# Second graph layer: H's two parts turned by TensorE with a unit matrix and added in the bank, two banks for the turning and two for the aggregate, rows normalised by ScalarE

## The chip, the cores and the metric

The kernel runs on one core of one Trainium2 chip. The metric is the device time of one execution in microseconds (us), and lower is better. Engines are named as the profile names them: PE is TensorE's matmul (PEld its weight load), DVE is VectorE, ACT is ScalarE, POOL is GpSimd, SP is SyncE.

## What is computed

Four graph networks run one after the other on 64 samples of 128 nodes with 128 features. After each of them the result is added to the running state and every row (one node of one sample) is normalised. The part that matters here is the second network with the normalisation in front of it:

```python
# x = layernorm(x + h), h the result of the first network, per row of 128
A_norm = A + jnp.eye(n, dtype=A.dtype)
deg = jnp.sum(A_norm, axis=0) + jnp.sum(A_norm, axis=1) - jnp.diagonal(A_norm)
dinv = jax.lax.rsqrt(deg)
A_hat = A_norm * dinv[:, None] * dinv[None, :]
agg = jnp.einsum('nm,bmd->bnd', A_hat, features)
x = agg.reshape(-1, d)
h = jax.nn.relu(_batchnorm(x @ W1.T + b1, g1, be1))     # 128 -> 256
out = h @ W2.T + b2                                     # 256 -> 128
out = _batchnorm(out, g2, be2)                          # over all 64*128 rows
```

The row normalisation is `(x - m) / sqrt(v + 1e-5)` over the 128 features. The batch normalisation takes mean and variance over all 8192 rows, so the first half of the network must be finished before the second half can begin.

## The kernel before

The samples are worked on in NG = 16 groups of GB = 4. One group is a tile of 128 x 512 (nodes by four times 128 features, or features by four times 128 nodes). The state `X` (128 x 64 x 128) stays in SBUF. The first network leaves its result in `H`, features by nodes, as two parts whose sum is the value: `HI`, rounded to the type fp32r, and `LO`, the rest. Within a group of H the four samples are interleaved, so a sample is read with a stride of four.

`l1_first` does the first half: add and normalise, aggregate with `m.ahat`, multiply with W1 (two matmuls, 128 to 2 x 128), and collect the statistics of the batch normalisation. `l1_second` does the second half: ScalarE's Relu with scale and bias of the batch normalisation, W2, statistics again. Each is a block of its own: all engines meet ahead of it and behind it. In each block every engine has its own program, and a group passes from engine to engine by semaphores. In `l1_first` the programs are written in slots: slot i works on group i-1, i-2 and so on, step by step (`live(i, behind)` says that group i-behind is at that step). Nothing reorders them; each engine takes its instructions in the order written, so an instruction that waits holds back all that stand behind it on its engine.

A group's way through `l1_first` before the change, with the lines of the profile:

- POOL adds H's two parts into `c_hsum` (L824).
- PE turns the sum by four transposes into PSUM bank 1 (L909). There is this one bank, so the next group's transposes wait until DVE has read it.
- DVE adds the bank to X (L740) and takes `bn_stats` of each of the four samples (L744), which gives mean and variance of the even and of the odd elements apart.
- POOL joins the halves by seven small operations of 128 x 4 (`group_stats`, L752 to L761) into mean and variance.
- ACT takes the square root (L881), DVE the reciprocal (L842), and then normalises the four samples by four `tensor_scalar` of 128 x 128 (L846).
- PE aggregates: four products with `ahat` (L117) into bank 0. ACT copies them to `c_agg` (L872). PE multiplies with W1's two tiles (L902) into a pair of banks (2 and 3, or 4 and 5). ACT adds the bias and writes `pre1` (L876). DVE takes `bn_stats` of the two tiles of 128 x 512 (L852).

DVE's order in one slot is: add and count group i-2, reciprocal and four normalisations of group i-3, two `bn_stats` of group i-5. At the end `batch_coef` (L776 to L782) is called once for each tile: DVE joins the statistics, ACT takes a square root, and DVE makes scale and shift.

In `l1_second` ACT makes two Relu tiles per group (L940), PE waits for both and then does two matmuls (L970), DVE adds the bias (L951) and at once takes `bn_stats` (L954); `batch_coef` follows once.

`gather_rows` and `root_rows` are helpers that the third network (`l2`) uses already: DVE joins a sample's statistics by four `bn_aggr` (L980), POOL adds the epsilon (L988) and raises to the power -0.5 (L990). There DVE also computes `below` = -mean/std (L1286), and ACT normalises a sample by one activation with scale and bias (L1193).

## Time and profile before

| | |
|---|---|
| median of 3 runs | 865.84 us (864.63 to 866.37) |
| the profiled execution | 865.93 us, of which 863.8 us is the span from first to last instruction |
| PE busy | 766.4 us, 89% of the span |
| DVE busy | 539.2 us, 62% |
| ACT busy | 447.7 us, 52% |
| POOL busy | 237.7 us, 28% |
| `l1_first` | from about 349 us to 424.4 us |
| `l1_second` | from 424.9 us to 460.6 us |

The time beside the span, 865.93 - 863.8 = 2.1 us, lies ahead of the first and behind the last instruction. Over the whole program PE is the busiest engine, but the change touches only the stretch from 349 to 461 us, and the shares of the whole span say little about it: this stretch has to be read by itself, by its windows and in order of time. A busy share of PE counts records that overlap one another, so the distance from one matmul to the next says more than the length of one. A matmul in plain f32 leaves two records in the trace; one in fp32r and a transpose leave one.

### The profile page before, as it was taken

Reading aid. Unit: us, or ns where it says so; the run is one execution under the profiler, and the core shown is the slowest. Engines: PE = TensorE matmul, PEld = TensorE weight load, DVE = VectorE, ACT = ScalarE, POOL = GpSimd, SP = SyncE. Lnnn points to the kernel's source line nnn. Section 1 sums busy time; section 2 is a strip of 40 time slices with the busy share of each in tenths; the row PEclk is TensorE's granted clock in tenths of the full one; section 3 lists DMA queues with packets and bytes.
Section 4 is the critical chain, followed back from the end, with each engine's and each line's share of the span. In section 5 each row is a group of like instructions: output and inputs, shape, how many; then the busy total and the mean of one; then the engine's idle time right before and its main releaser. Section 6 shows DMA issues by size and latency. Waiting matters only on the chain. (4 is left out here: it accounts for less than half of the span.)

```text
span 863.8 us, 12631 instructions
## 1 busy us (share of the span) xinstructions
PE 766.4 (89%) x4589; PEld 645.2 (75%) x4589; DVE 539.2 (62%) x1304; ACT 447.7 (52%) x784; POOL 237.7 (28%) x459
## 2 busy tenths in 40 slices
PE   2999988999999998588695899979699999999994
PEld 2899766889998887455233777879589999999893
DVE  4466697777777677699586778678422434333333
ACT  1233886666666565355583677245544344443431
POOL 1023363221110010766004676133202121211212
PEclk9999999999999999699896999989899999999998
DMA  4321700000000000000000000000000000000001
GB/s 153 98 74 38 223 0 1 1 0 2 1 1 1 0 1 1 0 1 1 1 0 1 1 1 2 1 1 2 1 1 1 25 14 25 13 25 19 19 25 38
DMA packets 14653, 17.54 MB, mean 20 GB/s; under 512 B 1152, under 2 KB 10112, under 8 KB 14464
## 3 DMA queue, kind: packets, MB, share of 16 engines
q1 hardware_dynamic: 14592, 16.74, 6.4%
q8 instruction: 37, 0.61, 0.3%
q14 instruction: 24, 0.20, 0.1%
HBM read 12.54 MB, written 4.19 MB: 19 GB/s over the span
## 5 line engine op out<-in xcount | busy, mean ns | idle before, releaser
L686 ACT ACTIVATE gates<-ps,lbias 128x512 f32<-128x512 f32 (+1 forms) x252 | 146.1, 638 | 19.5 <-PE ps L111 13.6
L628 POOL TENSOR_TENSOR H<-hf,H 128x512 fp32r<-128x512 f32 (+1 forms) x36 | 55.3, 1537 | 205.2 <-DVE H L706 205.2
L109 PE MATMUL ps<-H,lstm 128*128 128x512 f32 (+1 forms) x252 | 94.8, 376 | 7.5 <-ACT gates L686 5.3
L111 PE MATMUL ps<-H,lstm 128*128 128x512 f32 (+1 forms) x252 | 93.8, 372 | 0.0
L1408 ACT ACTIVATE f_h<-ps 128x512 f32<-128x512 f32 x96 | 57.5, 599 | 69.7 <-PE ps L111 66.2
L110 PE MATMUL ps<-H,lstm 128*128 128x512 f32 (+1 forms) x252 | 93.5, 371 | 0.0
L699 DVE TENSOR_TENSOR hf<-gates,tanc 128x512 f32<-128x512 f32 (+1 forms) x72 | 59.9, 832 | 38.8 <-ACT tanc L675 31.1
L130 DVE TENSOR_TENSOR f_a<-ps,f_a 128x512 fp32r<-128x512 f32 x32 | 22.1, 692 | 94.7 <-ACT f_a L123 94.7
L675 ACT ACTIVATE tanc<-cell 128x512 f32<-128x512 f32 (+1 forms) x72 | 42.1, 585 | 59.0 <-DVE cell L732 55.6
L109 PEld LDWEIGHTS ps<-H,lstm 128*128 128x128 f32 x252 | 48.2, 191 | 18.9 <-ACT gates L686 6.5
L1364 PE MATMUL ps<-whole,f_h 128*128 128x128 f32 x512 | 59.9, 275 | 0.7 <-ACT f_h L1408 0.7
L1364 PEld LDWEIGHTS ps<-whole,f_h 128*128 128x128 f32 x512 | 58.4, 192 | 1.1 <-ACT f_h L1408 1.1
L109 PE MATMUL ps<-hs,lstm 128*128 128x512 f32 (+1 forms) x144 | 52.1, 362 | 2.3 <-DVE hs L709 2.3
L111 PEld LDWEIGHTS ps<-H,lstm 128*128 128x128 f32 x252 | 48.0, 191 | 7.7
L110 PEld LDWEIGHTS ps<-H,lstm 128*128 128x128 f32 x252 | 48.3, 192 | 7.2
L752 POOL TENSOR_TENSOR f_ln<-f_stats 128x4 f32<-128x4 f32 x16 | 3.5, 216 | 181.5 <-DVE f_stats L744 181.5
L109 PE MATMUL ps<-f_a,late 128*128 128x512 f32 x128 | 52.1, 407 | 0.5 <-DVE f_a L130 0.5
L111 PE MATMUL ps<-hs,lstm 128*128 128x512 f32 (+1 forms) x144 | 51.6, 358 | 0.0
L110 PE MATMUL ps<-hs,lstm 128*128 128x512 f32 (+1 forms) x144 | 51.5, 357 | 0.0
L111 PE MATMUL ps<-f_a,late 128*128 128x512 f32 x128 | 50.7, 396 | 0.0
L110 PE MATMUL ps<-f_a,late 128*128 128x512 f32 x128 | 50.6, 395 | 0.0
L970 PE MATMUL ps<-c_hid,whole 128*128 128x512 f32 x64 | 30.8, 644 | 7.2 <-ACT c_hid L940 7.2
(228 smaller groups left out, 1868.6 us busy)
## 6 DMA issues: line engine op xcount, KB each, us to landing
xt<-in_xt SPq DMA_DIRECT2D x16, 256.0 KB, 2.7
out<-f_res SPq DMA_DIRECT2D x16, 256.0 KB, 2.3
lraw<-in_lstm_w SPq DMA_DIRECT2D x1, 2048.0 KB, 9.3
late_raw<-in_late_w SPq DMA_DIRECT2D x1, 768.0 KB, 4.3
whole<-in_whole_w SPq DMA_DIRECT2D x1, 576.0 KB, 4.2
gnn<-in_gnn_w SPq DMA_DIRECT2D x1, 192.0 KB, 2.3
row_i<-in_src SPq DMA_DIRECT2D x1, 128.0 KB, 3.5
row_i<-in_dst SPq DMA_DIRECT2D x1, 128.0 KB, 3.7
```

Source lines behind the costliest of these rows:

```text
L109: nc.tensor.matmul(out, wh, xh, start=start, stop=False)
L110: nc.tensor.matmul(out, wh, xl, start=False, stop=False)
L111: return nc.tensor.matmul(out, wl, xh, start=False, stop=stop)
L130: return nc.vector.tensor_tensor(out, psum, f32(hi), ALU.subtract)
L628: nc.gpsimd.tensor_tensor(lo_, cols(c, hf[:, c.q, 0:c.n]), f32(hi_), ALU.subtract).then_inc(H_done, 1)
L675: nc.scalar.activation(tanc[:, c.q, 0:c.n], cell[:, c.q, 0:c.n], ACT.Tanh).then_inc(tanh_done, 1)
L686: nc.scalar.activation(gates[:, c.q, g, 0:c.n], ps[:, 4 * c.q + g, 0:c.n], ACT.Tanh if g == 2 else ACT.Sigmoid, bias=m.lbias[:, col:col + ...
L699: nc.vector.tensor_tensor(hf[:, q, 0:c.n], gates[:, q, 3, 0:c.n], tanc[:, q, 0:c.n], ALU.mult).then_inc(h_raw, 1)
L752: nc.gpsimd.tensor_tensor(mean_, S[:, g, :, 1], S[:, g, :, 4], ALU.add)
L970: last = nc.tensor.matmul(ps[:, q, :], whole(m, "L1W2", t), hid[:, q, t, :], start=t == 0, stop=t == 1)
L1364: last = nc.tensor.matmul(ob, h2[:, t, c], whole(m, "L3W3", t), start=t == 0, stop=t == 3)
L1408: nc.scalar.activation(BUF[s][:, k, :], ps[:, BANK[s][k], :], ACT.Relu).then_inc(hi[s], 1)
```

## The change

In `l1_first`:

- POOL's sum is gone. PE turns a group by eight matmuls in the place of four transposes: for each sample HI times `c_unit` and then LO times `c_unit`, added up in the bank. `c_unit` is the unit matrix in fp32r, 128 x 128, which POOL copies once at the start.
- The turned group goes to bank 1 or bank 6 by turns, the aggregate to bank 0 or bank 7.
- The rows' statistics go the way of `l2`: four `bn_aggr` on DVE, then epsilon and power -0.5 on POOL; `group_stats`, ACT's square root and DVE's reciprocal are gone.
- DVE computes `below` (128 x 4). ACT normalises three of the four samples, DVE the fourth.
- The orders change. DVE's slot now begins with `below` and the normalisation of group i-3, then adds group i-2, takes one `bn_stats` of group i-5, the four of group i-2 and the `bn_aggr`, and the other one of group i-5. PE's slot is: turn group i-1, W1 for group i-4, aggregate group i-3.

In both halves `batch_coef` takes its root by POOL's power in the place of DVE's reciprocal and ACT's square root; in `l1_first` it is called once for both tiles. In `l1_second` each W2 matmul waits for its own Relu tile only, and DVE takes the `bn_stats` of a group behind the bias of the next.

The core of the diff; of `l1_first` and `l1_second` only the lines that come in stand here with what is around them, those that go out are in the code above:

```diff
@@ batch_coef @@
-def batch_coef(nc, v, act_wait, chain, stats, gamma, beta, scale, shift, tmp, rec_sem, root_sem):
-
-    chain(nc.vector.bn_aggr(tmp[:, 0:2], stats))
-    chain(nc.vector.tensor_scalar(tmp[:, 2:3], tmp[:, 1:2], EPS_NORM, None, ALU.add))
-    nc.vector.reciprocal(tmp[:, 3:4], tmp[:, 2:3]).then_inc(rec_sem, 1)
-    v.wait_ge(root_sem, act_wait)
-    chain(nc.vector.tensor_tensor(scale, gamma, tmp[:, 4:5], ALU.mult))
-    chain(nc.vector.tensor_tensor(tmp[:, 5:6], tmp[:, 0:1], scale, ALU.mult))
-    chain(nc.vector.tensor_tensor(shift, beta, tmp[:, 5:6], ALU.subtract))
+def batch_coef(nc, v, pool_root, chain, stats, gamma, beta, scale, shift, mv, tmp, spread):
+
+    for t, s in enumerate(stats):
+        last = chain(nc.vector.bn_aggr(mv[:, t, :], s), wait=t == len(stats) - 1)
+    nc.vector.tensor_scalar(tmp[:, 0, :], mv[:, :, 1], EPS_NORM, None, ALU.add).then_inc(spread, 1)
+    v.wait_ge(pool_root, 1)
+    chain(nc.vector.tensor_tensor(scale, gamma, tmp[:, 1, :], ALU.mult))
+    chain(nc.vector.tensor_tensor(tmp[:, 2, :], mv[:, :, 0], scale, ALU.mult))
+    chain(nc.vector.tensor_tensor(shift, beta, tmp[:, 2, :], ALU.subtract))
@@ l1_first @@
+        ON_ACT = GB - 1
+        TURN, AGG = (1, 6), (0, 7)
...
+                nc.gpsimd.memset(power[:, :], -0.5).then_inc(made, 1)
+                nc.gpsimd.tensor_copy(unit[:, :], m.ident[:, :]).then_inc(made, 1)
+                pool.wait_ge(made, 2)
+                def slot(i, parity):
                     if live(i, 2):
+                        root_rows(nc, pool, mv, power, i - 2, gathered, guarded, ready)
                 slots(DEPTH, slot)
+                pool.wait_ge(spread, 1)
+                nc.gpsimd.tensor_tensor(tmp[:, 1, :], tmp[:, 0, :], power[:, 0:2], ALU.pow).then_inc(root, 1)
             @block.vector
             def _(v):
+                def judge(g, t):
+                    v.wait_ge(kept, 2 * g + t + 1)
+                    nc.vector.bn_stats(st1[:, t, g, :], pre1[:, t, g, :]).then_inc(judged, 1)
+                def slot(i, parity):
+                    if live(i, 3):
+                        g = i - 3
+                        c = slice(g * GB, (g + 1) * GB)
+                        v.wait_ge(ready, g + 1)
+                        nc.vector.scalar_tensor_tensor(out=below[:, c], in0=mv[:, c, 0], scalar=-1.0, in1=mv[:, c, 1],
+                                                       op0=ALU.mult, op1=ALU.mult).then_inc(shifted, 1)
+                        for b in range(ON_ACT, GB):
+                            x, n = group4(X[:, g, :])[b], g * GB + b
+                            nc.vector.tensor_scalar(x, x, mv[:, n, 0:1], mv[:, n, 1:2], ALU.subtract,
+                                                    ALU.mult).then_inc(normed_v, 1)
                     if live(i, 2):
+                        g = i - 2
+                        v.wait_ge(turned, g + 1)
+                        nc.vector.tensor_tensor(X[:, g, :], ps[:, TURN[g % 2], :], X[:, g, :], ALU.add).then_inc(added, 1)
                     if live(i, 5):
+                        judge(i - 5, 0)
+                    if live(i, 2):
+                        v.wait_ge(added, g + 1)
+                        for b, x in enumerate(group4(X[:, g, :])):
+                            last = nc.vector.bn_stats(stats[:, g * GB + b, :], x)
+                        last.then_inc(counted, 1)
+                        gather_rows(nc, v, mv, stats, g, counted, gathered)
+                    if live(i, 5):
+                        judge(i - 5, 1)
                 slots(DEPTH, slot)
                 v.wait_ge(judged, 2 * NG)
+                batch_coef(nc, v, root, Chain(v, chs), [st1[:, t, :, :].rearrange("p g s -> p (g s)") for t in range(2)],
+                           m.vec[:, V_G1:V_G1 + 2], m.vec[:, V_BE1:V_BE1 + 2], m.bn1[:, 0, :], m.bn1[:, 1, :], mv1, tmp, spread)
             @block.scalar
             def _(act):
+                def slot(i, parity):
                     if live(i, 4):
+                        g = i - 4
+                        act.wait_ge(agged, g + 1)
+                        wait(act, wide, 2 * (g - 1))
+                        nc.scalar.activation(agg[:, g % 2, :], ps[:, AGG[g % 2], :], ACT.Copy).then_inc(copied, 1)
+                    if live(i, 3):
+                        g = i - 3
+                        act.wait_ge(shifted, g + 1)
+                        for b in range(ON_ACT):
+                            x, n = group4(X[:, g, :])[b], g * GB + b
+                            last = nc.scalar.activation(x, x, ACT.Identity, bias=below[:, n:n + 1], scale=mv[:, n, 1:2])
+                        last.then_inc(normed, 1)
+                    if live(i, 4):
+                        g = i - 4
                         for t in range(2):
+                            act.wait_ge(wide, 2 * g + t + 1)
+                            nc.scalar.activation(pre1[:, t, g, :], ps[:, 2 * (g % 2) + 2 + t, :], ACT.Identity,
                                                  bias=m.vec[:, V_B1 + t:V_B1 + t + 1]).then_inc(kept, 1)
+                slots(DEPTH - 1, slot)
             @block.tensor
             def _(pe):
                 def slot(i, parity):
+                    if live(i, 1):
+                        g = i - 1
+                        if g == 0:
+                            pe.wait_ge(made, 2)
+                        wait(pe, added, g - 1)
+                        for b, o in enumerate(group4(ps[:, TURN[g % 2], :])):
+                            nc.tensor.matmul(o, H[:, HI, g, b::GB], unit[:, :], start=True, stop=False)
+                            last = nc.tensor.matmul(o, H[:, LO, g, b::GB], unit[:, :], start=False, stop=True)
+                        last.then_inc(turned, 1)
                     if live(i, 4):
+                        g = i - 4
+                        pe.wait_ge(copied, g + 1)
+                        wait(pe, kept, 2 * (g - 1))
                         for t in range(2):
+                            nc.tensor.matmul(ps[:, 2 * (g % 2) + 2 + t, :], whole(m, "L1W1", t), agg[:, g % 2, :],
                                              start=True, stop=True).then_inc(wide, 1)
+                    if live(i, 3):
+                        g = i - 3
+                        pe.wait_ge(normed, g + 1)
+                        pe.wait_ge(normed_v, (GB - ON_ACT) * (g + 1))
+                        wait(pe, copied, g - 1)
+                        mm_each(nc, ps[:, AGG[g % 2], :], X[:, g, :], m.ahat[:, :]).then_inc(agged, 1)
+                slots(DEPTH - 1, slot)
@@ l1_second @@
+                nc.gpsimd.memset(power[:, :], -0.5).then_inc(made2, 1)
+                pool.wait_ge(made2, 1)
+                pool.wait_ge(spread2, 1)
+                nc.gpsimd.tensor_tensor(tmp[:, 1, :], tmp[:, 0, :], power[:, :], ALU.pow).then_inc(root2, 1)
             @block.scalar
             def _(act):
+                for i in range(NG):
+                    for t in range(2):
                         wait(act, prod, i - 1)
+                        nc.scalar.activation(hid[:, i % 2, t, :], pre1[:, t, i, :], ACT.Relu, bias=m.bn1[:, 1, t:t + 1],
+                                             scale=m.bn1[:, 0, t:t + 1]).then_inc(relu, 1)
             @block.vector
             def _(v):
+                def count(g):
+                    v.wait_ge(kept2, g + 1)
+                    nc.vector.bn_stats(st2[:, g, :], pre2[:, g, :]).then_inc(counted2, 1)
+                for g in range(NG):
+                    v.wait_ge(prod, g + 1)
+                    nc.vector.tensor_scalar(pre2[:, g, :], ps[:, g % 2, :], m.vec[:, V_B2:V_B2 + 1],
+                                            None, ALU.add).then_inc(kept2, 1)
+                    if g:
+                        count(g - 1)
+                count(NG - 1)
                 v.wait_ge(counted2, NG)
+                batch_coef(nc, v, root2, Chain(v, chs2), [st2[:, :, :].rearrange("p g s -> p (g s)")],
                            m.vec[:, V_G2:V_G2 + 1], m.vec[:, V_BE2:V_BE2 + 1], m.bn2[:, 0:1], m.bn2[:, 1:2],
+                           mv2, tmp, spread2)
             @block.tensor
             def _(pe):
+                for i in range(NG):
+                    wait(pe, kept2, i - 1)
+                    for t in range(2):
+                        pe.wait_ge(relu, 2 * i + t + 1)
+                        last = nc.tensor.matmul(ps[:, i % 2, :], whole(m, "L1W2", t), hid[:, i % 2, t, :], start=t == 0,
+                                                stop=t == 1)
+                    last.then_inc(prod, 1)
```

`root_rows`, which `l1_first` now calls, is not changed by the diff:

```python
    pool.wait_ge(gathered, g + 1)
    var = mv[:, g * GB:(g + 1) * GB, 1]
    nc.gpsimd.tensor_scalar(var, var, EPS_NORM, None, ALU.add).then_inc(guarded, 1)
    pool.wait_ge(guarded, g + 1)
    nc.gpsimd.tensor_tensor(var, var, power[:, :], ALU.pow).then_inc(ready, 1)
```

The order of DVE's instructions in the middle of `l1_first`, one slot of before (`c_st` is the statistics of `pre1`, `c_stats` that of the rows):

```order
L740 TENSOR_TENSOR X<-ps,X 128x512 [waits c1_turned]
L744 BN_STATS c_stats<-X 128x6 [waits c1_added]
L744 BN_STATS c_stats<-X 128x6 x3
L842 RECIPROCAL c_ln<-c_ln 128x4 [waits c1_rooted]
L846 TENSOR_SCALAR X<-X,c_ln 128x128 [waits c1_ready]
L846 TENSOR_SCALAR X<-X,c_ln 128x128 x3
L852 BN_STATS c_st<-pre 128x6 [waits c1_kept] x2
```

The same place with the change, from a group's `bn_stats` to the next one's (`c_mv` is mean and variance, then mean and 1/std, of a row):

```order
L856 BN_STATS c_stats<-X 128x6 [waits c1_added]
L856 BN_STATS c_stats<-X 128x6 x3
L992 BN_AGGR c_mv<-c_stats 128x2 [waits c1_counted]
L992 BN_AGGR c_mv<-c_stats 128x2 x3
L834 BN_STATS c_st<-pre 128x6 [waits c1_kept]
L841 SCALAR_TENSOR_TENSOR c_below<-c_mv 128x4 [waits c1_ready]
L845 TENSOR_SCALAR X<-X,c_mv 128x128
L850 TENSOR_TENSOR X<-ps,X 128x512 [waits c1_turned]
L834 BN_STATS c_st<-pre 128x6 [waits c1_kept]
L856 BN_STATS c_stats<-X 128x6 [waits c1_added]
```

Before, a group's normalisation stands behind the counting of the next group. Now it stands behind one `bn_stats` (L834) only, and the instruction that waits for POOL's root (L841) stands ahead of all of the next group's work.

PE's instructions in the middle of `l1_first`, one slot of before:

```order
L117 MATMUL ps<-ahat,X 128x128 [waits c1_copied,c1_normed]
L117 MATMUL ps<-ahat,X 128x128 x3
L902 MATMUL ps<-c_agg,whole 128x512 [waits c1_kept,c1_copied]
L902 MATMUL ps<-c_agg,whole 128x512
L909 MATMUL ps<-ident,c_hsum 128x128 [waits c1_added,c1_summed]
L909 MATMUL ps<-ident,c_hsum 128x128 x3
```

And with the change:

```order
L900 MATMUL ps<-c_unit,H 128x128 [waits c1_added]
L901 MATMUL ps<-c_unit,H 128x128
L900 MATMUL ps<-c_unit,H 128x128
L901 MATMUL ps<-c_unit,H 128x128
L900 MATMUL ps<-c_unit,H 128x128
L901 MATMUL ps<-c_unit,H 128x128
L900 MATMUL ps<-c_unit,H 128x128
L901 MATMUL ps<-c_unit,H 128x128
L909 MATMUL ps<-c_agg,whole 128x512 [waits c1_kept,c1_copied]
L909 MATMUL ps<-c_agg,whole 128x512
L117 MATMUL ps<-ahat,X 128x128 [waits c1_copied,c1_normed_v,c1_normed]
L117 MATMUL ps<-ahat,X 128x128 x3
```

Four transposes have become eight matmuls, and the turning now stands between a group's aggregate and its W1 product, where ACT's copy of the aggregate runs.

## Rows read from the trace of the kernel before

**Rows 1.** Busy time by stretch (us); behind PEclk stand DMA share and GB/s.

```profile
core 0: us, PE busy (x) PEld busy (x) DVE busy (x) ACT busy (x) POOL busy (x), PEclk, DMA share, GB/s
...
365.00:400.00 35.00, 29.76 (x144) 19.49 (x142) 34.20 (x109) 19.69 (x37) 24.51 (x70) 1.00 0.00 1
350.00:357.00 7.00, 3.33 (x12) 2.18 (x12) 3.19 (x11) 1.58 (x2) 5.83 (x14) 0.50 0.00 0
```

**Rows 2.** DVE in order of time, one slot: start us, duration us, line, operation.

```profile
388.14 1.28 DVE L852 BATCH_NORM_STATS2 c_st<-pre 128x6 f32<-128x512 f32 x2
389.34 0.68 DVE L740 TENSOR_TENSOR X<-ps,X 128x512 f32<-128x512 f32 x1
390.05 0.87 DVE L744 BATCH_NORM_STATS2 c_stats<-X 128x6 f32<-128x128 f32 x4
390.83 0.16 DVE L842 RECIPROCAL c_ln<-c_ln 128x4 f32<-128x4 f32 x1
391.04 1.11 DVE L846 TENSOR_SCALAR X<-X,c_ln 128x128 f32<-128x128 f32 x4
392.07 0.68 DVE L852 BATCH_NORM_STATS2 c_st<-pre 128x6 f32<-128x512 f32 x1
```

**Rows 3.** The third network's last group, all engines in order of time.

```profile
617.59 0.38 DVE L980 BATCH_NORM_AGGREGATE mv<-e_stats 128x2 f32<-128x6 f32 x4
...
618.05 2.07 ACT L1193 ACTIVATE X<-X,e_below,mv 128x128 f32<-128x128 f32 x5 [0.27 <-DVE e_below L1286]
618.06 0.23 POOL L988 TENSOR_SCALAR mv<-mv 128x4 f32<-128x4 f32 x1 [2.29 <-DVE mv L980]
618.37 1.03 POOL L990 TENSOR_TENSOR mv<-mv,d_power 128x4 f32<-128x4 f32 x1
619.43 0.16 DVE L1286 SCALAR_TENSOR_TENSOR e_below<-mv 128x4 f32<-128x4 f32 x1 [1.41 <-POOL mv L990]
```

**Rows 4.** Line 990's instructions: duration in ns min/median/max, first and last start.

```profile
L990 POOL TENSOR_TENSOR d_mv<-d_mv,d_power x16: 1037/1039/1048, 465.6 to 532.8; 128x4 f32<-128x4 f32 x16
```

**Rows 5.** One slot of PE, and ACT's copy in it, in order of time.

```profile
384.36 1.16 PE L117 MATMUL ps<-ahat,X 128*128 128x128 f32 x8 [0.57 <-DVE X L846]
...
385.36 1.88 PE L902 MATMUL ps<-c_agg,whole 128*128 128x512 f32 x4
...
385.73 0.58 ACT L872 ACTIVATE c_agg<-ps 128x512 f32<-128x512 f32 x1
...
387.07 0.63 PE L909 MATMUL ps<-ident,c_hsum 128*128 128x128 f32 x4
```

**Rows 6.** Start of the stage: POOL's sums and PE's first transposes.

```profile
349.05 3.90 POOL L824 TENSOR_TENSOR c_hsum<-H 128x512 f32<-128x512 f32 x3
350.37 0.73 PEld L909 LDWEIGHTS ps<-ident,c_hsum 128*128 128x128 f32 x4 [7.84 <-POOL c_hsum L824]
350.37 1.13 PE L909 MATMUL ps<-ident,c_hsum 128*128 128x128 f32 x4 [7.42 <-POOL c_hsum L824]
```

**Rows 7.** fp32r matmuls of the third network, each with weights of its own.

```profile
502.34 0.28 PE L110 MATMUL ps<-late,d_xt 128*128 128x256 f32 x1
502.45 0.28 PE L111 MATMUL ps<-late,d_xt 128*128 128x256 f32 x1
```

**Rows 8.** End of the first half, DVE: the coefficients of the batch normalisation.

```profile
420.77 0.59 DVE L776 BATCH_NORM_AGGREGATE c_tmp<-c_st 128x2 f32<-128x96 f32 x1
421.40 0.15 DVE L777 TENSOR_SCALAR c_tmp<-c_tmp 128x1 f32<-128x1 f32 x1
...
422.02 0.16 DVE L780 TENSOR_TENSOR bn<-vec,c_tmp 128x1 f32<-128x1 f32 x1 [0.27 <-ACT c_tmp L886]
...
424.23 0.16 DVE L782 TENSOR_TENSOR bn<-vec,c_tmp 128x1 f32<-128x1 f32 x1
```

**Rows 9.** The second half: first Relus, first and last group on DVE.

```profile
424.92 2.93 ACT L940 ACTIVATE c_hid<-pre,bn 128x512 f32<-128x512 f32 x4 [1.10 <-PEq L815]
...
430.31 0.75 DVE L951 TENSOR_SCALAR pre<-ps,vec 128x512 f32<-128x512 f32 x1 [5.92 <-PE ps L970]
...
457.27 0.75 DVE L951 TENSOR_SCALAR pre<-ps,vec 128x512 f32<-128x512 f32 x1 [0.34 <-PE ps L970]
```

More of the change, by code:

```diff
@@ L883, in _ @@
-                slots(DEPTH, slot)
-                for t in range(2):
-                    act.wait_ge(rec, t + 1)
-                    nc.scalar.activation(tmp[:, t, 4:5], tmp[:, t, 3:4], ACT.Sqrt).then_inc(root, 1)
+                slots(DEPTH - 1, slot)
             @block.tensor
@@ L955, in _ @@
-                slots(1, slot)
+                def count(g):
[7 more added lines that the diff above has]
+                        count(g - 1)
@@ L962, in _ @@
             def _(pe):
-                def slot(i, parity):
-                    if live(i, 1):
-                        q = (parity + 1) % 2
-                        pe.wait_ge(relu, 2 * i)
-                        wait(pe, kept2, i - 2)
-                        for t in range(2):
-                            last = nc.tensor.matmul(ps[:, q, :], whole(m, "L1W2", t), hid[:, q, t, :], start=t == 0,
-                                                    stop=t == 1)
-                        last.then_inc(prod, 1)
```

102 lines of the change are left out of this document (17 added, 85 removed).

## The prediction

> **What bounds the kernel now.** The change touches one stretch of the program, so I read the windows of that stretch first. In 35 us from the middle of the first half DVE is busy for 34.20 us, PE for 29.76, POOL for 24.51, ACT for 19.69, and the granted clock is 1.00, TensorE's upper level [rows 1]. DVE in order of time says the same: one slot runs from 388.14 to 392.07 us, 3.93 us, and no row in it carries an idle time [rows 2]. PE in the same slot waits 0.57 us, and for DVE's normalisation [rows 5]. So the first half runs at DVE's pace: two `bn_stats` of 512 (1.20 us from start to start), the add (0.71), four `bn_stats` of 128 (0.78), the reciprocal (0.21), four normalisations (1.03). The second half is nearly at PE's pace: a group every (457.27 - 430.31) / 15 = 1.80 us [rows 9], while W1's product, which has the same shapes as W2's, takes 385.36 to 387.07 = 1.71 us [rows 5].
>
> **What DVE is relieved of.** Per slot the reciprocal (0.21) and three of four normalisations (0.77, 0.26 each) go, 0.98 us in all; `below` (0.13 to 0.16 alone, about 0.07 behind other work, an estimate between 0.05 and 0.16) and four `bn_aggr` (0.38) come [rows 2, 3]. Four `bn_aggr` must also wait until the last `bn_stats` is written, 0.87 + 0.04 = 0.91 us from start to start in the place of 0.78. By DVE's work alone a slot would be 0.07 + 0.26 + 0.64 + 0.60 + 0.91 + 0.38 + 0.60 = 3.46 us. (0.64 is the add with a `bn_stats` behind it that need not wait for it, between the 0.60 and the 0.68 of the rows.)
>
> **Where the slot gets a new wait.** DVE's work is no longer what counts, because its instructions now stand in a ring with POOL. DVE aggregates group g, takes one `bn_stats`, and the next instruction is `below` of the same group g, which waits for POOL's epsilon and power. Everything of group g+1 is queued behind it. The end of the third network shows this ring bare, with the same instructions: `bn_aggr` starts at 617.59, POOL's epsilon at 618.06, the power at 618.37 for 1.03 us, and DVE's `below` at 619.43, after 1.41 us in which DVE had nothing else [rows 3]. From the start of `bn_aggr` to the start of `below` that is 1.84 us. The power costs 1037 to 1048 ns in all 16 of its uses in one group of rows [rows 4]; nothing suggests that it will be shorter here. Only one `bn_stats` (0.60) lies beside the wait of 1.41. Before, POOL's seven small operations and ACT's root had the whole counting of a slot to hide behind.
> The ring of one slot is then: `bn_aggr` to `below` 1.84, `below` 0.07, one normalisation 0.26, add 0.64, `bn_stats` of `pre1` 0.60, four `bn_stats` until `bn_aggr` 0.91: together **4.32 us**, against 3.93. The first three slots have no `pre1` yet: 1.84 + 0.07 + 0.26 + 0.71 + 0.91 = 3.79 us.
>
> **Do the other engines keep up with 4.32?** PE per slot: aggregate 1.00 and W1 1.71 [rows 5], and the turning. Four transposes take 0.63 with the first one's latency of some 0.28 in it, so 0.12 from one to the next [rows 5]; fp32r matmuls of 256 columns, each with its own weights, stand 0.11 apart [rows 7]. An fp32r matmul of 128 columns isn't in the trace. From below, half of 0.11 bounds it; from above a plain f32 matmul of that width: eight records, four matmuls, in 1.00 us, 0.25 each [rows 5]. I take 0.12, as in the nearest type and in the transposes of the nearest width: eight cost 0.94 us, and PE's slot is 3.65 us.
> The Trainium skill, "TensorE: Matmul & The Clock Gate", section "LDWEIGHTS (loading the stationary operand)", gives a weight load as columns over 1.2 GHz, 107 ns for 128. By that rule the weight load sets the distance and the turning costs 0.86 us, where my row gives 0.94; no ring but PE's would change, and the sum stands.
> Counted from `below` of a group: ACT's three normalisations end at about 1.45 (five take 2.07, so 0.41 each [rows 3]), PE aggregates at 1.5, ACT copies from 2.9 to 3.45 (1.37 from aggregate to copy, 0.58 for the copy [rows 5]), PE turns meanwhile, W1 runs until 5.2, and the next aggregate is wanted at 4.32 + 1.5 = 5.8. That leaves 0.6 us of slack. ACT has 0.58 + 1.24 + 1.4 = 3.2 us per slot (1.4 for the two bias tiles, an estimate from the copy, which is as large). The two turning banks take away a wait that isn't last now: 0.57 us of PE's idle time is DVE's normalisation, not the bank. They are worth nothing in the steady slot. POOL's sum of 1.3 us per group [rows 6] is off the path too, as POOL is.
>
> **The sum for the first half.** POOL starts at 349.05 [rows 6]. Clearing `power` and copying the unit matrix may cost between 0.1 and the 1.3 us of one of the three sums there; it is a quarter of a sum in columns, I take 0.6, so PE starts at 349.65. There the clock is at 0.50, the lower level of 1.2 GHz [rows 1], and four transposes take 1.13 [rows 6], so eight take 2.0 and the first add is at 351.7 (before: 350.37 + 1.13 = 351.5). Three short slots of 3.79 and twelve of 4.32 lead to the last add: 351.7 + 11.4 + 51.8 = 414.9. Then 0.64 + 0.60 + 0.91 + 1.84 = 3.99 to the last `below`, 418.9. Behind it: `below` 0.16, ACT 1.25, hand-over 0.05, aggregate to copy 1.37, copy 0.58, hand-over 0.05, W1 1.88, bias 0.7, last `bn_stats` 0.75 with its hand-over: 6.8 us, to 425.7. Before, this point is the start of `bn_aggr` at 420.77 [rows 8]. **+4.9 us.**
>
> **The coefficients.** Before: 420.77 to 424.23 + 0.16 = 3.62 us for two rounds, 1.81 each, of which 0.63 is up to the epsilon, 0.62 from there to the product with gamma, and 0.56 the rest [rows 8]. With the change there is one round: 0.59 + 0.63, epsilon 0.15, over to POOL and back 0.09 + 1.03 + 0.03 [rows 3], and 0.56 = 3.1 us. **-0.5 us.** If the power on 128 x 2 were much shorter than on 128 x 4 this would be up to 0.8 us less.
>
> **The second half.** PE starts after one Relu instead of two, 0.7 us earlier (four take 2.93 [rows 9]). Each later group gets PE's own 1.71 instead of 1.80: 15 x 0.09 = 1.3 us, if all of the difference is the wait for the second Relu; none of it at worst. At the end DVE does the `bn_stats` of group 14 behind the bias of group 15, so one more of them, 0.6 us, lies behind the last product, and POOL's 1.15 takes the place of 0.62 - 0.18 = 0.44 for reciprocal and root: +0.7. Together -0.7 - 1.3 + 0.6 + 0.7: **-0.7 us**, between -0.7 and +0.6.
> Sum: 4.9 - 0.5 - 0.7 = +3.7 us. The profiled execution took 865.93 us, 0.09 above the median of the runs; the forecast is 865.93 + 3.7 = **869.6 us**.
>
> **The rivals.** First, *PE becomes the bound*: the 128-wide fp32r matmul costs what plain f32 does. At 0.25 us eight take 2.0, and PE's slot is 1.00 + 1.71 + 2.0 = 4.71 us; it passes the ring from 0.20 us a matmul on. The twelve slots then cost 0.39 more each, 4.7 us, and the first turning, at half the clock, 2.0 us more: 869.6 + 6.7 = 876.3 us. For it speaks that no row shows this form; against it that fp32r is a quarter of f32's price in wide products. Chance 0.17.
> Second, *faster*: the root comes back in time, and the relief of DVE shows. The way from `bn_aggr` to `below` would have to be 1.84 - 0.67 = 1.17 us, for then PE's 3.65 is the slot: 12 x 0.67 + 3 x 0.14 = 8.5 us less, 861.1 us. It decides at 1.84 - 0.39 = 1.45, where the slot is 3.93 again. Against it stand all of the power's rows, which leave no room. Chance 0.06.
> Third, *no difference*: the ring closes in about 4.15 us, because DVE's operations overlap more closely than I took from rows in which they had to wait; 12 x 0.17 = 2 us less, 867.6 us or below. Chance 0.10.
> The forecast with its neighbours up to about 874 us has 0.67.
>
> **How the numbers follow.** A measurement of this kernel tells about 0.2%, 1.7 us, from no change. The forecast, PE's bound and what lies between are slower: 0.84. The range reaches up to the first rival, 876.5, and down to 866.8, so that most of the third is in it; it leaves out the faster case and a part of the third.
>
> **What would show it.** In the profile after: `below` (L841) with 0.7 to 0.9 us of DVE's idle time ahead of it, released by POOL's power, in about 15 slots; a distance of 4.3 us between adds; DVE's busy share in the stage down from 98% to some 80%; no idle time of PE that the turning banks release. The rows of L900 and L901 give the price of the turning: 0.12 us apart or more than 0.2. I'd be wrong if POOL's power were short, if the adds stood 3.7 us apart, or if PE had no idle time between its slots.

## The result, and the profile after

| | before | with the change |
|---|---|---|
| median of the runs compared here | 866.11 us (864.63 to 867.42) | 875.03 us (873.48 to 876.00) |
| ratio, with its 95% interval | | 1.0102 (1.0079 to 1.0125) |
| the profiled execution | 865.93 us, span 863.8 | 873.48 us, span 871.4 |
| PE busy | 766.4 us | 784.6 us |
| DVE busy | 539.2 us | 529.3 us |
| POOL busy | 237.7 us | 215.1 us |

The change makes the kernel 1.0% slower. The time lies in the range, and the sign is the forecast's. The cost is not: +8.9 us between the medians and +7.55 us between the profiled executions, where +3.7 was forecast. 875.03 us lies 5.4 us above the forecast and 1.3 below the first rival, in the part of the range that reaches up to that rival. The profiled execution is the fastest of the four, so the stages below explain 7.6 of the 8.9 us.

The windows of the kernel after, in the three stretches that [rows 1] show of before (columns: stretch, length, busy time of PE, PEld, DVE, ACT, POOL with their counts, granted clock, DMA share, GB/s):

```profile
350.00:357.00 7.00, 5.63 (x24) 5.44 (x24) 3.36 (x14) 1.25 (x3) 1.30 (x2) 0.50 0.00 0
362.00:366.00 4.00, 4.00 (x12) 2.48 (x11) 2.79 (x13) 1.37 (x2) 1.06 (x2) 0.50 0.01 2
365.00:400.00 35.00, 35.00 (x157) 27.82 (x156) 26.02 (x101) 23.71 (x47) 10.10 (x16) 0.98 0.00 0
```

In the steady stretch DVE has fallen from 34.20 to 26.02 busy microseconds and POOL from 24.51 to 10.10, as intended. PE has gone from 29.76 to 35.00 of 35: it has no gap left. Whether it is now the bound, and not the ring of DVE and POOL, is what e2 and e12 below decide. One slot of the kernel after in order of time, PE and PEld first (start us, duration us, engine, line, operation, out<-in, count, idle time before it in brackets):

```profile
388.09 0.31 PEld L900 LDWEIGHTS ps<-c_unit,H 128*128 128x128 f32 x1
388.11 0.42 PE L900 MATMUL ps<-c_unit,H 128*128 128x128 f32 x1
388.30 0.33 PEld L901 LDWEIGHTS ps<-c_unit,H 128*128 128x128 f32 x1
388.37 0.40 PE L901 MATMUL ps<-c_unit,H 128*128 128x128 f32 x1
388.53 0.33 PEld L900 LDWEIGHTS ps<-c_unit,H 128*128 128x128 f32 x1
388.61 0.39 PE L900 MATMUL ps<-c_unit,H 128*128 128x128 f32 x1
...
390.01 1.93 PE L909 MATMUL ps<-c_agg,whole 128*128 128x512 f32 x4
391.78 1.05 PE L117 MATMUL ps<-ahat,X 128*128 128x128 f32 x8
...
392.59 0.42 PE L900 MATMUL ps<-c_unit,H 128*128 128x128 f32 x1
```

The turning runs from 388.11 to 390.01, 1.90 us for eight products, which follow each other every 0.234 us. W1 takes 1.77 and the aggregate 0.81: together 4.48 us. DVE and POOL in the same slot of the kernel after, with the ACT row that matters (`pre`, the biased product of W1):

```profile
386.24 0.16 DVE L841 SCALAR_TENSOR_TENSOR c_below<-c_mv 128x4 f32<-128x4 f32 x1 [0.88 <-POOL c_mv L1002]
386.32 0.34 DVE L845 TENSOR_SCALAR X<-X,c_mv 128x128 f32<-128x128 f32 x1
386.57 0.69 DVE L850 TENSOR_TENSOR X<-ps,X 128x512 f32<-128x512 f32 x1
386.65 0.69 ACT L886 ACTIVATE pre<-ps,vec 128x512 f32<-128x512 f32 x1 [0.98 <-PE ps L909]
387.37 0.69 DVE L834 BATCH_NORM_STATS2 c_st<-pre 128x6 f32<-128x512 f32 x1
387.98 0.86 DVE L856 BATCH_NORM_STATS2 c_stats<-X 128x6 f32<-128x128 f32 x4
388.87 0.38 DVE L992 BATCH_NORM_AGGREGATE c_mv<-c_stats 128x2 f32<-128x6 f32 x4
389.16 0.66 DVE L834 BATCH_NORM_STATS2 c_st<-pre 128x6 f32<-128x512 f32 x1
389.34 0.23 POOL L1000 TENSOR_SCALAR c_mv<-c_mv 128x4 f32<-128x4 f32 x1 [3.13 <-DVE c_mv L992]
389.65 1.04 POOL L1002 TENSOR_TENSOR c_mv<-c_mv,c_power 128x4 f32<-128x4 f32 x1
390.72 0.16 DVE L841 SCALAR_TENSOR_TENSOR c_below<-c_mv 128x4 f32<-128x4 f32 x1 [0.90 <-POOL c_mv L1002]
391.06 0.69 DVE L850 TENSOR_TENSOR X<-ps,X 128x512 f32<-128x512 f32 x1
```

The ring is there as it was drawn: `bn_aggr` 388.87 to `below` 390.72 is 1.85 us (forecast 1.84), the power takes 1.04, DVE waits 0.88 to 0.90 us for it in the thirteen slots from 367.45 on (1.47 to 1.60 in the first three, which have no `bn_stats` of `pre1` beside the wait). Only its period is longer than its parts: the add starts at 386.57 and the `bn_stats` of `pre1` 0.80 later, where 0.60 is its own distance. That `bn_stats` waits for ACT's `pre` (386.65 + 0.69 = 387.34), and ACT had waited 0.98 us for PE's W1. So PE reaches into the ring by 0.2 us per slot and sets the distance between adds, 391.06 - 386.57 = 4.49 and 4.46 in turn.

**Where the time went**, stage by stage in the two profiled executions:

| stage | before | after | difference | forecast |
|---|---|---|---|---|
| the first network, up to POOL's or PE's start | | | +0.4, a difference between runs | 0 |
| first half, to the first of `batch_coef` | 420.77 | 430.95 | +10.2 with the 0.4 in it, +9.8 without | +4.9 |
| coefficients | 3.62 | 2.60 | -1.0 | -0.5 |
| second half with its coefficients | 36.19 | 34.65 | -1.54 | -0.7 |
| sum | | | +7.6 | +3.7 |

The ends of the first half and the coefficients, kernel after:

```profile
417.90 0.68 DVE L850 TENSOR_TENSOR X<-ps,X 128x512 f32<-128x512 f32 x1
...
430.95 1.03 DVE L777 BATCH_NORM_AGGREGATE c_mv<-c_st 128x2 f32<-128x96 f32 x2
432.02 0.17 DVE L778 TENSOR_SCALAR c_tmp<-c_mv 128x2 f32<-128x2 f32 x1
432.27 0.70 POOL L828 TENSOR_TENSOR c_tmp<-c_tmp,c_power 128x2 f32<-128x2 f32 x1 [10.29 <-DVE c_tmp L778]
...
434.08 2.93 ACT L955 ACTIVATE c_hid<-pre,bn 128x512 f32<-128x512 f32 x4 [3.89 <-PEq L816]
438.41 0.75 DVE L966 TENSOR_SCALAR pre<-ps,vec 128x512 f32<-128x512 f32 x1 [4.85 <-PE ps L983]
...
467.07 0.55 POOL L947 TENSOR_TENSOR c_tmp<-c_tmp,c_power 128x1 f32<-128x1 f32 x1 [32.91 <-DVE c_tmp L778]
```

The first half misses by 4.9 us, and its adds divide that. The first is at 351.93 (forecast 351.7) and the fourth at 363.52 (363.1). From there to the sixteenth at 417.90 it is 54.4 us and not 51.8: +2.6. The tail behind the last add is 13.05 us and not 10.8: +2.25, since PE is behind by then and has its backlog to finish. One of the twelve slots, 367.84 to 373.16, is 5.32 us long; ahead of it the window 362 to 366 shows the clock at 0.50, the level of 1.2 GHz, while PE has no gap. In the kernel before the same window shows 0.99.

### The profile page after: what moved, and what is told of

It reads as the page before. It is cut to its first block and busy times, and to the rows that moved or that the text cites. A ratio compares the mean times of both kernels' runs of the same rounds, so it can differ in the third digit from the quotient of the medians.

```text
span 871.4 us, 12599 instructions
## 1 busy us (share of the span) xinstructions
PE 784.6 (90%) x4653; PEld 668.1 (77%) x4653; DVE 529.3 (61%) x1313; ACT 461.0 (53%) x812; POOL 215.1 (25%) x367
## 5 line engine op out<-in xcount | busy, mean ns | idle before, releaser
L123 ACT ACTIVATE f_s<-ps 128x512 fp32r<-128x512 f32 x16 | 9.6, 597 | 48.6 <-PE ps L1376 48.6
```

## The experiments

The theory after the result: **the weight load of the turning is what costs**. It reads H with a stride of four elements, takes 0.33 us in place of 0.19, and sets PE's slot at 4.48 us. The rivals: the ring of DVE and POOL; the fp32r type in narrow products; the width; the bank; the second half. All edits are made to the kernel with the change unless it is said otherwise. Medians and intervals are each against the runs of the kernel before that were made beside them. Four of the kernels (e5, e7, e10, e12) turn other rows than the reference's and so give wrong results: they price instructions, and none of them could take the place of the kernel. e5, e6, e7 and e11 were run once each.

| run | median | ratio (95%) | distance between adds |
|---|---|---|---|
| the change | 875.03 | 1.0102 (1.0079 to 1.0125) | 4.47 |
| e1 the old turning | 882.04 | 1.0190 (1.0172 to 1.0208) | 5.34 |
| e2 `below` late | 875.02 | 1.0110 (1.0092 to 1.0127) | 4.47 |
| e3 both | 866.26 | 1.0001 (0.9991 to 1.0011) | 3.83 |
| e4 second half alone | 866.24 | 1.0007 (0.9997 to 1.0017) | 3.92 |
| e8 one turning bank | 874.93 | 1.0108 (1.0085 to 1.0131) | 4.47 |
| e12 weights in a row | 870.13 | 1.0047 (1.0030 to 1.0064) | 4.27 |
| e10 weights in a row, reordered | 862.43 | 0.9956 (0.9941 to 0.9971) | 3.56 |
| e9 old turning, reordered | 862.28 | 0.9950 (0.9934 to 0.9966) | 3.56 |

### e1: the old turning back

```
-    nc.tensor.matmul(o, H[:, HI, g, b::GB], unit[:, :], start=True, stop=False)
-    last = nc.tensor.matmul(o, H[:, LO, g, b::GB], unit[:, :], start=False, stop=True)
+    last = nc.tensor.transpose(o, hsum[:, g % 2, b::GB], m.ident[:, :])    # hsum: POOL's sum, L826
```

> The changed kernel with the turning of before: POOL adds H's two parts (1.3 us a group) and PE does four transposes, everything else as changed, two banks each included. Theory A (PE is the bound of the changed kernel, because an fp32r matmul with H's strided samples as weights costs 0.234 us, and DVE's ring with POOL's power at about 4.3 us comes next): PE falls to about 3.0 us a slot, the distance between adds falls from 4.5 to 4.3 us and no further, the start and the end of the half get shorter by some 2 to 3 us, the time is 869 to 871 us. Theory B (the ring with POOL alone is the bound, PE's full row is only what fits into it): nothing but the start changes, 873 to 875 us. Theory C (the turning is the whole loss): 3.9 us or less a slot and at most 864 us.

It came out slower still, 882.04 us, with a slot of 5.34: none of the three theories allowed for that. PE is no longer the bound; what became longer is a DVE instruction of 128 x 4. The same stretch in the trace of e1:

```profile
379.85 1.04 POOL L1004 TENSOR_TENSOR c_mv<-c_mv,c_power 128x4 f32<-128x4 f32 x1
380.86 1.26 POOL L826 TENSOR_TENSOR c_hsum<-H 128x512 f32<-128x512 f32 x1
380.93 1.22 DVE L845 SCALAR_TENSOR_TENSOR c_below<-c_mv 128x4 f32<-128x4 f32 x1 [0.90 <-POOL c_mv L1004]
382.07 0.33 DVE L849 TENSOR_SCALAR X<-X,c_mv 128x128 f32<-128x128 f32 x1
...
389.72 0.56 PEld L903 LDWEIGHTS ps<-ident,c_hsum 128*128 128x128 f32 x4
...
389.83 0.64 PE L903 MATMUL ps<-ident,c_hsum 128*128 128x128 f32 x4
```

POOL goes from the power straight into the sum for a later group, DVE's `below` is released by the power at the same moment, and it ends when the sum ends: 1.22 us in place of 0.16. That is 1.06 us more in the ring: 4.27 (e12, below) + 1.06 = 5.33. The same run shows it without the sum: in its last two slots POOL has none left, `below` takes 0.17 and 0.16 us, and the adds stand 4.27 apart. So the time of this run cannot price the turning, but the last two rows can: the four transposes read `c_hsum` with the same stride of four and take 0.64 us, as in [rows 5]. The time shows that POOL's sum, which I had called off the path, is on it as soon as it meets `below`. That the change drops the sum is worth this much in the order that it chose.
The Trainium skill, "GPSIMD Engine Reference", section "8. Key points", says that GpSimd shares its SBUF interfaces with VectorE and contends with VectorE instructions that read two SBUF inputs or run in a two-port mode. `below` has two SBUF inputs (mean and 1/std), and the trace agrees, with 1.22 us; e11 below takes one of them away.

### e2 and e3: `below` behind the next `bn_aggr`

```
+    ... add, bn_stats x4 and bn_aggr of group i-2, between them bn_stats of pre1
     if live(i, 3):
         v.wait_ge(ready, g + 1)
         ... below and the one normalisation of group i-3
-    ... add, bn_stats x4 and bn_aggr of group i-2
```

> The changed kernel with one move in DVE's slot: below and the normalisation of group i-3 stand behind the bn_aggr of group i-2 instead of at the slot's head, so POOL's power has nearly a whole slot. The turning stays. Theory A: DVE's 0.9 us of waiting for POOL goes, but PE's 4.47 us a slot stays, so the distance between adds stays at 4.4 to 4.5 us and the time at 873 to 876 us. Theory B (the ring with POOL is the bound): 3.7 us or less a slot and 862 to 865 us.

> Both edits together, the old turning and the later normalisation. Theory A: neither PE (3.0 us) nor the ring binds, DVE's own work does, 3.5 us a slot; 15 slots x 1.0 us less than the changed kernel and a shorter start: 856 to 861 us, below both kernels. Theory B: as the later normalisation alone, 862 to 865 us. If a third wait stands behind the two (ACT's chain of copy, three normalisations and two bias tiles, 3.2 us of work): 3.9 us or more a slot and 863 to 867 us.

e2 breaks the ring: POOL's power of a group has a whole slot to come back. The time stays where it is, 875.02 us, and the slot at 4.47, as theory A had it. The window of e2, and under it DVE's wait in the order of time:

```profile
365.00:400.00 35.00, 35.00 (x157) 27.35 (x157) 26.66 (x100) 25.29 (x48) 10.67 (x16) 1.00 0.00 0
```

```profile
381.53 0.69 DVE L834 BATCH_NORM_STATS2 c_st<-pre 128x6 f32<-128x512 f32 x1 [0.94 <-ACT pre L886]
```

DVE waits as long as before, 0.94 us, but for ACT's `pre`, which is PE's lateness. So the ring is not what binds in the changed kernel. With the old turning as well (e3) the slot falls to 3.83 and the time to 866.26, level with the kernel before. There `below` stands at 383.39 and POOL's sums at 381.13 and 384.96, so they don't meet, and `below` takes 0.13. The 856 to 861 us of theory A are missed; the third wait behind the two is there, DVE waiting for ACT's `pre`:

```profile
381.60 0.69 DVE L838 BATCH_NORM_STATS2 c_st<-pre 128x6 f32<-128x512 f32 x1 [0.45 <-ACT pre L890]
```

### e4: the second half alone, in the kernel before

```
-    (l1_second of before, and its batch_coef)
+    (l1_second and batch_coef of the change; l1_first stays)
```

> The kernel before with only the second half of the change: Relu tiles waited for one by one, bn_stats one group later, root of its coefficients by POOL. By the two traces this half took 35.66 us before and 34.12 after: 1.5 us less, 864.3 to 864.8 us beside 866. By the prediction's own term (-0.7 us) 865.2 us.

No gain can be measured: 866.24 us, -0.3 to +1.5 us against the kernel before, so both expectations are missed. In its trace the second half takes 35.59 us against 36.19, -0.6. The cause of what is missing to the -1.54 of the change stands in the windows of the same two microseconds, from the first bias on. First the kernel with the change, then e3, then e12:

```profile
438.41:440.41 2.00, 2.00 (x6) 0.81 (x5) 1.03 (x2) 1.80 (x3) 0.00 (x0) 1.00 0.00 0
```

```profile
428.34:430.34 2.00, 2.00 (x4) 0.79 (x4) 0.75 (x1) 1.52 (x2) 0.00 (x0) 0.78 0.00 0
```

```profile
433.48:435.48 2.00, 2.00 (x3) 0.77 (x3) 0.75 (x1) 1.52 (x2) 0.00 (x0) 0.50 0.00 0
```

The instructions are the same, and PE is busy throughout in all three; the clock is at 1.00, 0.78 and 0.50. The second bias comes 1.72, 2.23 and 2.81 us after the first, and the second half takes 34.65, 35.49 and 36.09 us. The first bias comes 4.86 us into the half in the change and 5.20 in e3. So some 0.8 us of the -1.54 (0.34 + 0.51) goes with a clock that came back early in this one execution. How full PE was until then doesn't explain it: e2 and e8, where PE is as full as in the change, take 35.38 and 35.44 us. What decides it stays open.

### e5 and e12: the same products, weights in a row

```
-    H[:, HI, g, b::GB]
+    H[:, HI, g, b * 128:(b + 1) * 128]          # LO likewise
```

> The changed kernel, but each of the eight turning matmuls takes 128 neighbouring columns of H as weights in place of every fourth, so what is turned are other rows than the reference's; the count, the type (fp32r) and the width (128) stay. If the stride of four makes the price: weight loads of 190 ns instead of 330 and matmuls 0.11 to 0.12 us apart instead of 0.234, PE's turning 0.94 us, the distance between adds 4.3 us. If narrow fp32r makes it: 0.234 us apart as now.

> The kernel with neighbouring columns of H as weights once more (other rows than the reference's are turned), now timed against before in rounds, since its one look stands for the cell of the four in which only the weight load is cheap. If the strided weight load accounts for what the prediction missed, the ratio to before is that of the forecast, 869.6 / 865.8 = 1.004, 868 to 871 us; if the one look was a chance, 873 us or more as the changed kernel.

The load of neighbouring columns takes 0.19 us in place of 0.33, and the products stand 0.11 apart in place of 0.234. From the trace of e5:

```profile
385.92 0.19 PEld L900 LDWEIGHTS ps<-c_unit,H 128*128 128x128 f32 x1
...
386.20 0.28 PE L900 MATMUL ps<-c_unit,H 128*128 128x128 f32 x1
386.32 0.28 PE L901 MATMUL ps<-c_unit,H 128*128 128x128 f32 x1
386.43 0.28 PE L900 MATMUL ps<-c_unit,H 128*128 128x128 f32 x1
```

This is the kernel of my forecast: a turning at 0.12 us a product. e5 took 868.69 us in its one run, and e12 measures the same kernel at 870.13 us, ratio 1.0047; the forecast was 869.6 against 865.84, which is 1.0043. The slot is 4.27 (forecast 4.32), the tail from 414.92 to 425.67 is 10.75 (forecast 10.8), and PE is busy 33.25 of 35 us. So one number in the sum of the first half was wrong. The total fits better than its parts, though: beside the kernel before, e12's profiled execution starts the first half 0.7 us later, loses 4.2 in it (forecast 4.9), gains 1.0 in the coefficients and 0.1 in the second half at its late clock, and is another 1.0 us longer behind both.

At the lower clock the stride costs far less. In the first turning, at a granted clock of 0.50, products with weights in a row stand 0.21 apart (e12, 350.37 to 350.59) and strided ones 0.23 (350.06 to 350.29 in the trace after).

The Trainium skill, "SBUF — State Buffer", section "Door 1: The DMA port swizzle (why `[64,N]` ≈ `[32,N]`)", says that SBUF is read in lines of 16 bytes and that each access to a new line pays. A stride of four f32 is 16 bytes, so each element of the strided load is in a line of its own. e5 against the change agrees, 0.19 against 0.33 us; the loads of the transposes, with the same stride, don't. From the trace of before (ns, lowest, median and highest of the 64):

```profile
L909 PEld LDWEIGHTS ps<-ident,c_hsum x64: 195/208/230, 350.4 to 406.9; 128*128 128x128 f32 x64
```

### e6 and e7: the type and the width

```
e6   -    unit = sb("c_unit", [128, 128], F32R)            and H[...]
     +    unit = sb("c_unit", [128, 128])                  and f32(H[...])
e7   -    unit[128 x 128],  o = group4(ps[:, TURN[g % 2], :])[b]
     +    unit[128 x 256],  o = ps[:, TURN[g % 2], (b % 2) * 256:(b % 2) * 256 + 256]
```

> The changed kernel with the same eight products in plain f32 (weights from H, still every fourth column, and the unit matrix as f32). If the stride makes the price whatever the type: two records of 0.23 us for each product, 0.47 us a product, turning 3.7 us, adds over 6 us apart. If the price belongs to fp32r's weight load with a stride: two records of 0.12 us each, 0.24 to 0.25 us a product, the same turning of 1.9 to 2.0 us and about the same time.

> The changed kernel with 256 moving columns in each turning matmul (the unit matrix twice over, into half a bank, so the turned group is not the reference's). If the weight load sets the distance, the width costs nothing: 0.234 us apart as now. If the moving columns set it (narrow fp32r at a quarter of the speed, and full speed from 256 on): 0.11 to 0.12 us apart. If both add up: 0.29 us or more.

In plain f32 each product has two records, and each of them costs the same 0.234 as one of fp32r; the trace of e6:

```profile
383.15 0.63 PE L901 MATMUL ps<-c_unit,H 128*128 128x128 f32 x2
383.61 0.63 PE L900 MATMUL ps<-c_unit,H 128*128 128x128 f32 x2
384.08 0.63 PE L901 MATMUL ps<-c_unit,H 128*128 128x128 f32 x2
```

That is 0.47 a product, a slot of 6.34 us and 899.98 us in all, as the stride's theory had it. With 256 columns moved instead of 128 (e7) nothing changes in the distance; its trace:

```profile
385.67 0.40 PE L902 MATMUL ps<-c_unit,H 128*128 128x256 f32 x1
385.90 0.40 PE L903 MATMUL ps<-c_unit,H 128*128 128x256 f32 x1
```

0.234 us again, and a slot of PE of 4.48. So it is neither the narrow fp32r product nor the number of columns moved, but the load. (e7's time, 873.21 us, is 1.8 below the median of the change. In its trace the clock is at 1.00 from 356 us on, in the change from 366; PE has a lead, and the adds stay 4.27 apart to the end while PE falls behind.)

### e8: one bank for the turning

```
-    TURN, AGG = (1, 6), (0, 7)          wait(pe, added, g - 1)
+    TURN, AGG = (1, 1), (0, 7)          wait(pe, added, g)
```

> The changed kernel with one bank for the turning (bank 1 for every group, PE waits until the add of the group before has read it) and two for the aggregate. The prediction held the second turning bank to be worth nothing in the steady slot: PE turns behind the aggregate, when the add has been done for over 1 us; 0 to 0.3 us a slot, 873 to 877 us. If the second bank is what lets PE run without a gap: 0.5 us a slot and 882 us.

874.93 us and 4.47: the second turning bank is worth nothing here.

### e9, e10 and e11: what beats both

e9 takes e3 and puts the first `bn_stats` of `pre1` behind `below`, beside the second; e10 does that with the turning of e5.

```
-    judge(i - 5, 0)         # between the add and the bn_stats of group i-2
     ... below and the normalisation of group i-3
+    judge(i - 5, 0)
     judge(i - 5, 1)
```

> The old turning and the later normalisation, and DVE's first bn_stats of pre1 moved behind the normalisation, beside the second. With the old turning and the later normalisation alone a slot took 3.83 us, in a ring of DVE and ACT: below, ACT's three normalisations, the first bias tile, and a bn_stats of it that stood ahead of the next group's counting (0.45 us of waiting). Theory: with the move that wait goes, DVE's own work is 3.46 us and PE's ring with ACT (aggregate, copy, W1) 3.56 us, so 3.6 us a slot and 861 to 863 us, below both kernels. Rival: POOL's sum of H's parts reads SBUF when DVE has below or the normalisation to do and holds them, as it held below for 1.2 us with the old turning alone: 3.9 us or more a slot, 866 us or above.

> The changed kernel with neighbouring columns of H as weights (other rows than the reference's are turned), and with the normalisation and both bn_stats of pre1 behind the counting of the next group. It takes away both bounds that were named, the 0.234 us of a strided weight load and the ring with POOL's power, and POOL has no sum. Theory: DVE 3.46 and PE 3.56 to 3.65 us a slot, 860 to 863 us, 6 to 9 us less than the 868.7 of the neighbouring columns alone. If ACT's order (copy, three normalisations, two bias tiles) is a third bound: 3.9 us or more a slot, 865 us or above.

Both reach a slot of 3.56 and beat the kernel before by 0.4 to 0.5% (862.28 and 862.43 us); of the two only e9 computes what the reference does. The rival of e9, that POOL's sum would hold `below` or the normalisation, did not come: they don't meet. The window of e9, and under it a part of one slot in order of time:

```profile
365.00:400.00 35.00, 32.88 (x160) 21.75 (x159) 34.35 (x128) 30.67 (x60) 25.08 (x30) 1.00 0.00 1
```

```profile
385.15 0.69 DVE L844 TENSOR_TENSOR X<-ps,X 128x512 f32<-128x512 f32 x1
385.30 1.27 POOL L826 TENSOR_TENSOR c_hsum<-H 128x512 f32<-128x512 f32 x1 [0.17 <-PE ps L902]
385.88 0.87 DVE L848 BATCH_NORM_STATS2 c_stats<-X 128x6 f32<-128x128 f32 x4
387.08 0.13 DVE L855 SCALAR_TENSOR_TENSOR c_below<-c_mv 128x4 f32<-128x4 f32 x1
```

DVE is busy 34.35 of 35 us again, with 3.56 us of work instead of 3.93. The rows also show what POOL's sum does not disturb: the add, which reads one operand from PSUM, and `bn_stats` run beside it at their usual 0.69 and 0.87.

e11 asks whether `below` was held in e1 because it reads two inputs:

```
-    nc.vector.scalar_tensor_tensor(out=below, in0=mean, scalar=-1.0, in1=1/std, op0=mult, op1=mult)
+    nc.vector.tensor_scalar(below, mean, -1.0, None, mult)
```

> The kernel with the old turning alone (5.34 us a slot, below lasting 1.22 us beside POOL's sum), but below is made by an operation that reads one tensor, minus the mean, instead of two; it leaves the product with 1/std out. If POOL's two-input sum holds a DVE operation with two SBUF inputs: below lasts 0.2 us, the slot falls to 4.3 us or so, and the time by some 14 to 16 us, to 866 to 870. If it holds any DVE operation that touches SBUF: below or the normalisation behind it lasts 1.2 us as now, and 5.3 us a slot.

From its trace:

```profile
381.86 1.26 POOL L826 TENSOR_TENSOR c_hsum<-H 128x512 f32<-128x512 f32 x1
381.92 1.23 DVE L845 TENSOR_SCALAR c_below<-c_mv 128x4 f32<-128x4 f32 x1 [0.89 <-POOL c_mv L1003]
```

With one input it is held just as long, 1.23 us, with a slot of 5.33 and 884.21 us, so a second SBUF input is not needed for it. But the edit also makes the instruction a `tensor_scalar`, and the other condition that was cited above, a two-port mode, is not ruled out for it: no row shows the mode. Which property decides stays open; a source in PSUM or another type was not tried.

### What the four corners say

| | strided weights | weights in a row |
|---|---|---|
| `below` ahead of the add | 4.47, 1.0102 | 4.27, 1.0047 |
| `below` behind `bn_aggr` | 4.47, 1.0110 | 3.56, 0.9956 |

(The last corner, e10, has the first `bn_stats` of `pre1` moved as well. With the old turning that move alone is worth 0.5%, from e3's 1.0001 to e9's 0.9950, so it is likely to have a good part in this corner; it was not tried apart.) Repairing the ring alone gains nothing, repairing the load alone gains half a per cent, both and the move gain 1.5%. PE's slot of 4.48 lies on top, the ring's 4.27 only 0.2 us beneath it.

## Why the forecast was right in sign and half as large as the cost

- **DVE's relief and the ring**: right. DVE falls from 34.20 to 26.02 of 35 us (74%, where some 80% was named), `below` waits 0.9 us for POOL's power in the steady slots, and with the load repaired (e12) the slot is 4.27 against 4.32 forecast and the tail 10.75 against 10.8.
- **"I take 0.12"**: this is the step that failed. The turning matmul costs 0.234 us. I took the distance of transposes and of fp32r products whose weights lie in a row, and set the upper bound, 0.25, by plain f32's two records, so the number was inside my bounds for a wrong reason. The condition that I named for the first rival was the type; e6 and e7 show that type and width have nothing to do with it. PE's slot is 4.48 and not 3.65, and PE became the bound: the first rival's place and almost its price (0.234 of its 0.25). It cost 2.6 us in the slots and 2.25 in the tail, together the 4.9 that the first half missed. The 2.6 need the late clock as well: a PE without slack can't catch up on what it fell behind at the low clock. In e7 the products cost the same, but the clock is up 10 us earlier: there the twelve slots take 51.3 us, as forecast, and only the tail is long, 12.98. That the slots of the change are longer because of the late clock is read from these two executions; no run sets the clock.
- The rows did not give this away. The transposes of before read `c_hsum` with the same stride, and their loads take about 0.21 us each; I carried their 0.12 to a matmul of the same shape, as if the two were one kind of instruction. They differ just where the operand is strided. Why the transposes are spared stays open; a plain matmul on `c_hsum`, or a transpose of H, was not tried.
- **The first rival's 876.3** lies so near the measured 875.03 partly by luck. It had 4.7 us more in the slots, where 2.6 came, and 2.0 more in the first turning, where 0.15 came; the 2.25 of the tail it did not have. The range held the result because it was drawn up to this rival, which had a chance of 0.17; the forecast and its neighbours, up to 874 us, had 0.67.
- **The signs that were named**: of those against the forecast one came true, and the other two (a short power, adds 3.7 us apart) did not. PE has no idle time between its slots, and the rows of L900 and L901 stand more than 0.2 us apart; the adds stand 4.47 apart and not 4.3.
- **The slack of 0.6 us for PE** fell with that step, as it was reckoned from 3.65.
- **POOL's sum "is off the path too"**: wrong for the order that the change chooses. Put back there, it holds `below` for 1.22 us (e1). In the order of before it was off the path.
- **The second bank worth nothing**: right (e8).
- **Coefficients, -0.5**: measured -1.0. The exception that I had priced came true: the power on 128 x 2 takes 0.70 us and not 1.04. The rest is the two `bn_aggr`, 1.07 us to the epsilon and not 0.59 + 0.63.
- **Second half, -0.7**: e3 shows 35.49 - 36.19 = -0.70 and e4 -0.6, but that e3 hits the number is luck, as two terms missed and cancelled. The first bias comes 0.72 earlier (forecast 0.7). The groups gain 0.70 and not 1.3, since the first of them stands at the low clock; the others stand 1.72 apart, as forecast. The end costs 0.72 and not 1.3: the power on 128 x 1 took 0.55, which I had at 1.04. The change itself has the same end, +0.73, and with its earlier clock -1.06 and -1.21 before it, together -1.54.
- **The start**: 351.93 against 351.7, of which 0.4 was there before the first half began. Clearing `power` and copying the unit matrix took 0.3 us and not 0.6. The first turning took 2.16 us (349.77 to 351.93) where 2.0 was forecast, and 2.01 with the weights in a row (e12, 350.10 to 352.11).
- **The chances**: slower, which had 0.84, came. "No difference" (e3, e4) and "faster" (e9, e10) are real, but as other kernels.

## What to carry to other kernels

Price a new matmul by its weight load too, at the stride at which it will be read, and not by a transpose's: a view `[:, b::4]` of f32 doubled the cost of eight narrow products at the upper clock here, and left four transposes alone. When an engine's work is cut, redraw the slot of every other engine before looking for the new ring: two bounds of 4.48 and 4.27 us lay so close that repairing either alone showed half the gain or none. And a short operation that is released by POOL should not stand where POOL starts its next long one.

## What was not expected of the hardware

- In an ordinary matmul a weight load of 128 columns with a stride of four f32 takes 0.33 us and the products follow every 0.234 us; in a row it is 0.19 and 0.11. In a transpose the same stride costs nothing that the rows show (loads of 0.21 us, 0.64 us for four). Type (e6) and moved width (e7) make no difference. Where the granted clock was 0.50 the distances were 0.23 and 0.21: there the stride costs next to nothing.
- A DVE instruction of 128 x 4 was held for 1.22 us beside POOL's sum of two tiles in SBUF, whether it had two inputs (e1) or one (e11), while `bn_stats` and an add from PSUM were not.
- POOL's power has a price that depends on its width: 1.04, 0.70 and 0.55 us for 128 x 4, 128 x 2 and 128 x 1, so about 0.4 us and 0.16 for each column, by these three numbers.
- The same second half took 34.65, 35.49 and 36.09 us, with a mean granted clock of 0.95, 0.91 and 0.88 (the change, e3, e12).
